# A first batch in another order, fewer loads in stage one, one joint root, and the first two routed tiles loaded in stage one

**Profiler page.** One profiled execution on the slowest core, in us unless ns is written; L12 is line 12 of the kernel. 1 busy time (PEld: TensorE's weight loads), 2 busy tenths in 40 slices (PEclk: granted clock), 3 DMA queues, 4 the chain that ended last, 5 costly groups with the idle time before them and its releaser, 6 DMA issues. The chain is left out here.

```text
span 1381.6 us, 21915 instructions
## 1 busy us (share of the span) xinstructions
PE 1166.5 (84%) x7861; PEld 1016.1 (74%) x7861; DVE 962.2 (70%) x2367; ACT 805.1 (58%) x1390; POOL 347.3 (25%) x319
## 2 busy tenths in 40 slices
PE   1544698797897897897987988779999999999996
PEld 1323476576676676676775777679999999999996
DVE  3674569568568667676686466178888888888883
ACT  1312355445554553553554434379999999999994
POOL 5302142041041041131221202013333333333332
PEclk9765799999999999999999997879999999999998
DMA  5010000000001011011000102088888888888882
GB/s 169 8 34 27 16 32 31 31 32 31 32 32 50 13 62 32 13 50 31 28 20 16 40 4 106 27 268 229 226 229 226 221 211 230 217 219 223 225 229 24
DMA packets 141774, 136.15 MB, mean 99 GB/s; under 512 B 48682, under 2 KB 127668, under 8 KB 141668
## 3 DMA queue, kind: packets, MB, share of 16 engines
q1 hardware_dynamic: 122948, 111.68, 25.7%
q0 software_dynamic: 14304, 18.75, 8.2%
q10 hardware_dynamic: 4416, 4.34, 0.9%
HBM read 109.42 MB, written 25.33 MB: 98 GB/s over the span
## 5 line engine op out<-in xcount | busy, mean ns | idle before, releaser
L1284 DVE TENSOR_TENSOR wlo<-raw,whi 128x512 fp32r<-128x512 f32 x312 | 219.7, 716 | 20.8 <-ACT whi L1237 16.7
L529 ACT ACTIVATE shared_hraw<-bank,b1s 128x512 f32<-128x512 f32 x128 | 88.2, 689 | 193.3 <-PE bank L1037 180.8
L1237 ACT CAST whi<-raw 128x512 fp32r<-128x512 f32 x312 | 191.6, 616 | 15.1 <-DMA raw<-in_L_ffn_W_r_dram 15.1
L1020 PE MATMUL bank<-whs,shared_hhi 128*128 128x256 f32 x512 | 150.2, 293 | 50.0 <-DVE shared_hlo L755 50.0
L1209 PE MATMUL bank<-xhi,whi 128*128 128x256 f32 x624 | 176.0, 282 | 6.9 <-DVE wlo L1284 6.9
L1189 PE MATMUL bank<-whi,hhi 128*128 128x256 f32 x624 | 179.7, 288 | 0.0
L1189 PE MATMUL bank<-whi,hlo 128*128 128x256 f32 x624 | 176.4, 283 | 0.0
L1209 PE MATMUL bank<-xlo,whi 128*128 128x256 f32 x624 | 176.3, 283 | 0.0
L1209 PE MATMUL bank<-xhi,wlo 128*128 128x256 f32 x624 | 176.1, 282 | 0.0
L755 DVE TENSOR_TENSOR shared_hlo<-shared_hraw,shared_hhi 128x512 fp32r<-128x512 f32 x128 | 89.9, 706 | 122.4 <-ACT shared_hhi L532 119.4
L1189 PE MATMUL bank<-wlo,hhi 128*128 128x256 f32 x624 | 175.0, 281 | 0.0
(11 more groups left out here) (263 smaller groups left out, 2697.9 us busy)
## 6 DMA issues: line engine op xcount, KB each, us to landing
raw<-in_L_ffn_W_r_dram SPq DMA_DIRECT2D x78, 1024.0 KB, 5.4
xt<-sorted_tokens SPq DMA_DIRECT2D x39, 260.0 KB, 2.8
xb<-in_x_dram SPq DMA_DIRECT2D x8, 512.0 KB, 4.3
cb<-in_ctx_dram SPq DMA_DIRECT2D x8, 512.0 KB, 3.7
xr<-in_x_dram SPq DMA_DIRECT2D x8, 512.0 KB, 3.5
out_dram<-base ACTq DMA_DIRECT2D x8, 512.0 KB, 3.1
sorted_tokens<-chunk SPq DMA_DIRECT2D x9, 260.0 KB
out_dram<-yt,token POOLq DMA_INDIRECT x78, 4.0
```

The source lines that it names most:

```text
L529: nc.scalar.activation(hraw[:, k % NHB, :], up_bank[k % 2][:, :], ACT.Gelu, bias=b1s[:, k // M, k % M:k % M + 1]).then_inc(gelu_done, 1)
L1020: last = mm(down_bank[j // 2][:, (j % 2) * D:(j % 2 + 1) * D], h[:, k % NHB, j * P:(j + 1) * P], w[:, e, wsl], start=k == 0 and t == 0 and ...
L1237: nc.scalar.copy(whi[i][:, psl], raw[i][:, psl]).then_inc(t_whi, 1)
L1284: nc.vector.tensor_tensor(wlo[i][:, psl], raw[i][:, psl], whi[i][:, psl].bitcast(fp32), ALU.subtract).then_inc(t_wlo, 1)
```

**Old kernel.**

| what | us |
|---|---|
| median of three runs | 1380.26 |
| lowest, highest run | 1378.24, 1380.6 |
| the profiled execution's own time | 1384.11 |
| its span in the trace | 1381.6 |
| TensorE busy in the span | 1166.5 (84%) |
| VectorE busy | 962.2 (70%) |
| ScalarE busy | 805.1 (58%) |
| TensorE busy in 0 to 140 us | 55.9 |
| TensorE busy in 220 to 720 us | 429.7 |
| TensorE busy in 940 to 1381.6 us | 430.5 |

**Reference program.**

```python
x = x + mlstm(q=layernorm(x), k=ctx, v=ctx)    # 8 batches of 512 tokens, width 256, 8 heads
u = layernorm(x)
x = x + ffn(u)

def mlstm(q, k, v):                  # per batch
    ig = [q, k, v] @ igate_w.T + igate_b ; fg likewise
    cs = cumsum(log_sigmoid(fg))
    log_D = where(causal, cs[s] - cs[t] + ig[t], -inf)
    D = exp(log_D - max(log_D))
    C = (q @ k.T / sqrt(32)) * D
    h = (C / (max(|sum(C)|, exp(-max_log_D)) + 1e-6)) @ v
    return layernorm(h) * ln_scale

def ffn(u):                          # 2 shared experts, top 2 of 8 routed ones, hidden 1024
    expert(g, W1, b1, W2, b2) = gelu(rmsnorm(u) * g @ W1 + b1) @ W2 + b2
    scores = sigmoid(u @ centroids)
    gk, i = top_k(scores, 2) ; gk = gk / sum(scores)
    return u + sum of shared experts + sum_k gk * routed expert i_k
```

**Patch.** The load queue keeps only x and the context in the first part, and the gates' weights and biases come in four broadcast loads instead of twelve; the weights follow after the barrier, in two groups. GpSimd's fill of the selection rows waits for the first q. START puts the weight steps beside the first gate chain and leaves out the second batch's front. A list of its own for batch 0, FIRST, puts that front between units. The two roots that follow each other, of the layer norm and of the RMS norm, become one joint root. The shared scale g_s goes into the weights' split instead of into unT, so hand_over has no scaling. The buffers of tiles 0 and 1 lie where the first stage can fill them (big, qcT), and their loads are issued as soon as the tables are known and the scatters have landed. An idle product has a definition, and no list has its step.

```diff
+        big = [sb(whole, "big_0", [P, 2 * WN]), sb(whole, "big_1", [P, 2 * WN])]
+        qcT = sb(whole, "qcT", [P, 2 * KD, S])
+        raw = big
...
+        def tile_loads(sp, n, first, second):
+
+            i = n % 2
+            e = sp.value_load(tile_expert[0:1, n:n + 1], min_val=0, max_val=NE - 1)
+            at = sp.value_load(tile_at[0:1, n:n + 1], min_val=0, max_val=NE * RR)
+            first()
+            sp.dma_start(xt[i][:, :, :], xs_v[bass.ds(at, 1)].rearrange("n p j d -> (n p) j d")).then_inc(t_x[i], 16)
+            sp.dma_start(raw[i][:, 0:WN].rearrange("p (k h) -> p k h", k=KD),
+                         w1_v[bass.ds(e, 1)].rearrange("e p k h -> (e p) k h")).then_inc(t_w1[i], 16)
+            sp.dma_start(raw[i][:, WN:2 * WN].rearrange("p (m d) -> p m d", m=M),
+                         w2_v[bass.ds(e, 1)].rearrange("e p m d -> (e p) m d")).then_inc(t_w2[i], 16)
+            second()
+            with nc.allow_non_contiguous_dma(reason="a bias column per hidden chunk"):
+                sp.dma_start(b1[i][:, :], b1_v[bass.ds(e, 1)].rearrange("e p m -> (e p) m")).then_inc(t_b1[i], 16)
...
-                for n in range(PIECES - 1):
-                    sp.dma_start(slots_w[n], w_piece(n)).then_inc(s_wload, 16)
-                with nc.allow_non_contiguous_dma(reason="small transposed vectors"):
-                    sp.dma_start(lnsc[:, :], ln_scale.rearrange("(o d) -> o d", o=1).to_broadcast([P, D])).then_inc(s_load, 16)
-                    sp.dma_start(cent[:, :, :], centroids.rearrange("(k p) e -> p k e", p=P)).then_inc(s_load, 16)
-                    sp.dma_start(gs_col[:, :], g_s.rearrange("(k p) -> p k", p=P)).then_inc(s_load, 16)
-                    for e in range(NS):
-                        sp.dma_start(b1s[:, e, :], b1_s[e, :].rearrange("(m p) -> p m", p=P)).then_inc(s_load, 16)
...
-                    for r in range(NR):
-                        sc.dma_start(gw_nat[IG + r * NH:IG + (r + 1) * NH, :], ig_w).then_inc(s_gate, 16)
-                        sc.dma_start(gw_nat[FG + r * NH:FG + (r + 1) * NH, :], fg_w).then_inc(s_gate, 16)
-                    for r in range(NR):
-                        sc.dma_start(ig_bias[r * NH:(r + 1) * NH, :], ig_b.rearrange("(h o) -> h o", o=1)).then_inc(s_gate, 16)
-                        sc.dma_start(fg_bias[FG + r * NH:FG + (r + 1) * NH, :], fg_b.rearrange("(h o) -> h o", o=1)
-                                     ).then_inc(s_gate, 16)
-
+                    for at, w in ((IG, ig_w), (FG, fg_w)):
+                        sc.dma_start(gw_nat[at:at + HR, :], w.unsqueeze(0).to_broadcast([NR, NH, 3 * D])).then_inc(s_gate, 16)
+                    for dst, v in ((ig_bias[0:HR, :], ig_b), (fg_bias[FG:KE, :], fg_b)):
+                        sc.dma_start(dst, v.rearrange("(r h o) -> r h o", r=1, o=1).to_broadcast([NR, NH, 1])).then_inc(s_gate, 16)
...
-        START = "S F 0 w w 0 w w F 1 w w 1 w w 2 w w 2 w w 3 w w 3 w w T T T V V V W X g r r c".split()
+        START = "f f f f w w w f w w w f w w w S w w w 0 w w 0 w w 1 1 2 2 3 3 T T T V V V W X".split()
+        FIRST = ("H U g U g U g U g U g U g U S 0 U 0 U A 1 U F 1 Q 2 U F 2 B U P 3 U 3 D U G T E T T U R V U V V R W X C").split()
         ORDER = "S 0 H 0 U A 1 U F 1 U Q 2 U F 2 B U P 3 U 3 D U G T E U T U T U R V U V U V U R U W U X C U".split()
-        assert ORDER.count("U") == U and START.count("w") == PIECES
+        assert ORDER.count("U") == U and FIRST.count("U") == U and START.count("w") == PIECES
...
-            for _ in parts["front"](0):
-                pass
             backs, fronts, routes = {}, {}, {}
             for b in range(-1, B):
                 k = 0
-                for step in START if b < 0 else ORDER:
+                for step in START if b < 0 else FIRST if b == 0 else ORDER:
...
+                with nc.allow_non_contiguous_dma(reason="small transposed vectors"):
+                    sp.dma_start(gs_col[:, :], g_s.rearrange("(k p) -> p k", p=P)).then_inc(s_gs, 16)
+                for n in range(PE_W):
+                    sp.dma_start(slots_w[n], w_piece(n)).then_inc(s_wload, 16)
+                for n in range(PE_W, PIECES - 1):
+                    sp.dma_start(slots_w[n], w_piece(n)).then_inc(s_wload_1, 16)
+                with nc.allow_non_contiguous_dma(reason="small transposed vectors"):
+                    sp.dma_start(lnsc[:, :], ln_scale.rearrange("(o d) -> o d", o=1).to_broadcast([P, D])).then_inc(s_load, 16)
+                    sp.dma_start(cent[:, :, :], centroids.rearrange("(k p) e -> p k e", p=P)).then_inc(s_load, 16)
+                    for e in range(NS):
+                        sp.dma_start(b1s[:, e, :], b1_s[e, :].rearrange("(m p) -> p m", p=P)).then_inc(s_load, 16)
...
+                sp.wait_ge(s_scat, 16 * TOPK * J * B)
+                sp.wait_ge(tables_known, 1)
+                for n in range(2):
+                    tile_loads(sp, n, lambda: None, lambda: None)
...
+                pool.wait_ge(q_ready, 1)
                 nc.gpsimd.memset(spare[:, 0:J * NH * P], 0.0).then_inc(s_const, 1)
...
+                    if n % PE_W < KD * HID // S:
+                        k = n % PE_W // (HID // S)
+                        nc.scalar.activation(piece(whs, n), slots_w[n], ACT.Copy, scale=gs_col[:, k:k + 1]).then_inc(s_whs, 1)
+                    else:
+                        nc.scalar.copy(piece(whs, n), slots_w[n]).then_inc(s_whs, 1)
...
-                    sc.wait_ge(xraw_ready, b + 1)
+                    sc.wait_ge(unT_ready, b + 1)
                     nc.scalar.copy(xhs[:, :, :], unT[:, :, :]).then_inc(xhs_ready, 1)
...
+                def newton(own, square, product, v, root):
+
+                    own.done(ts(root.bitcast(i32), v.bitcast(i32), -0.5, float(0x5F3759DF), ALU.mult, ALU.add))
+                    for _ in range(3):
+                        own.done(tt(square, root, root, ALU.mult))
+                        own.done(stt(product, square, -0.5, v, ALU.mult, ALU.mult))
+                        own.done(stt(root, product, 1.5, root, ALU.add, ALU.mult))
+
                 def rsqrt(own, v, e, nw):
 
                     own.done(ts(nw[:, 2, :], v, e, None, ALU.add))
-                    own.done(ts(nw[:, 3, :].bitcast(i32), nw[:, 2, :].bitcast(i32), -0.5, float(0x5F3759DF),
-                                ALU.mult, ALU.add))
-                    for _ in range(3):
-                        own.done(tt(nw[:, 0, :], nw[:, 3, :], nw[:, 3, :], ALU.mult))
-                        own.done(stt(nw[:, 1, :], nw[:, 0, :], -0.5, nw[:, 2, :], ALU.mult, ALU.mult))
-                        own.done(stt(nw[:, 3, :], nw[:, 1, :], 1.5, nw[:, 3, :], ALU.add, ALU.mult))
+                    newton(own, nw[:, 0, :], nw[:, 1, :], nw[:, 2, :], nw[:, 3, :])
...
                     own.done(ts(f[:, 2, :], att_bank[3][FG:KE, :], fg_bias[FG:KE, :], 0.0, ALU.add, ALU.min))
+                    yield
                     dve.wait_ge(logsig_ready, b + 1)
-                    yield
                     own.done(tt(f[:, 2, :], f[:, 2, :], f[:, 0, :], ALU.subtract))
...
                     moments(own, x1, bn6, mv)
-                    rsqrt(own, mv[:, :, 1], LN_EPS, nw)
-                    yield
-                    own.done(normed(hh, x1, mv, nw))
-                    own.done(tt(nw[:, 0, :], nw[:, 3, :], nw[:, 3, :], ALU.mult))
-                    own.done(tt(nw[:, 4, :], nw[:, 0, :], mv[:, :, 1], ALU.mult))
-                    rsqrt(own, nw[:, 4, :], RMS_EPS, nw)
+                    ts(roots[:, 2, 0, :], mv[:, :, 1], LN_EPS, None, ALU.add)
+                    own.done(ts(roots[:, 2, 1, :], mv[:, :, 1], 1.0 + RMS_EPS, LN_EPS * RMS_EPS, ALU.mult, ALU.add))
+                    newton(own, *(roots[:, n, :, :].rearrange("p r j -> p (r j)") for n in range(4)))
                     yield
                     if b > 0:
                         dve.wait_ge(s_scat, 16 * TOPK * J * b)
                     for j in range(J):
-                        last = ts(un[:, j, :], hh[:, j, :], nw[:, 3, j:j + 1], None, ALU.mult)
+                        last = ts(un[:, j, :], x1[:, j, :], mv[:, j, 0:1], roots[:, 3, 1, j:j + 1], ALU.subtract, ALU.mult)
                     last.then_inc(un_ready, 1)
-                    own.done(nc.vector.reciprocal(nw[:, 4, :], nw[:, 3, :]))
+                    yield
+                    for j in range(J):
+                        ts(hh[:, j, :], x1[:, j, :], mv[:, j, 0:1], roots[:, 3, 0, j:j + 1], ALU.subtract, ALU.mult)
+                    own.done(nc.vector.reciprocal(roots[:, 4, 0, :], roots[:, 3, 1, :]))
+                    own.done(tt(nw[:, 4, :], roots[:, 4, 0, :], roots[:, 3, 0, :], ALU.mult))
...
-                    dve.wait_ge(unT_ready, b + 1)
-                    dve.wait_ge(logit_done, b + 1)
-                    for k in range(KD):
-                        last = ts(unT[:, k, :], unT[:, k, :], gs_col[:, k:k + 1], None, ALU.mult)
-                    last.then_inc(xraw_ready, 1)
```

(115 more changed lines are left out.)

**Effect.** Change in run time: -2.9%.

| | before | after |
|---|---|---|
| median, us | 1380.43 | 1339.93 |
| lowest to highest of four runs | 1378.24 to 1383.44 | 1338.57 to 1341.0 |
| ratio, 95% interval | | 0.9705, 0.9684 to 0.9725 |
| span in the trace | 1381.6 | 1337.6 |
| VectorE busy | 962.2 | 939.9 |

The time lies 3.9 us above the forecast of 1336 us and inside its range. The terms are another matter.

What follows compares the result with a forecast made beforehand. It took the dependent chain to bound the opening, and batch 0's order as the largest term. Gains before the first unit, at hand-overs and at the tile stage summed to 47 us, cut to 44: 1336 us, 8 in 10 within 1318 to 1354.

Steps and rivals of the forecast that it cites:

- The opening: Start to the first batch's logits, where only the dependent chain was said to set the time: -17 us.
- the barrier (8): First statistics, at 18.07 us behind the load queue, come at about 10 us with two loads ahead: -8 us.
- the fill (4): GpSimd's fill comes after q, so the first root's small steps no longer slow from 0.16 to 0.95 us: -4 us.
- The weight steps: Opening: six weight steps placed inside the first gate chain give back about 4 us of the gain.
- From the state to the logits: First batch: ten fewer weight steps and no second batch's norm save about 5 us, the joint root 4.
- the order of batch 0: Batch 0's logits to next hand-over: units beside the second batch's front; some 120 us instead of 136, -16 us.
- The steady batches: Later hand-overs lose unT's scaling, VectorE has 3.5 us less per batch: -10 us in all.
- 4 off the chain to un: First batch, ahead of the units: the joint root shortens the chain to un by 4 us.
- The tile loads: Start of the tile stage: loading tiles early takes about 4 us off the 9.22 us wait before xT.
- the 3 us that the forecast had cut for the clock: Whole kernel: the summed gain of 47 us was cut to 44 for a lower clock.

**Why the sum was right and its largest term wrong.**

- Main cause of the gain, 1380.43 to 1339.93 us. Two groups of parts carry it, each shown by undoing it. With the weights' loads ahead of the first barrier again, GpSimd's fill beside the first root and the first tiles' loads late, the kernel's span rises by 16.8 us (ratio 0.9831 where the change has 0.9705); with two roots in series and the scale on unT it rises by 19.9 us (0.9858). They were not undone in one kernel; side by side they make 36.7 of the 44.0 us between the traces, and by ratio 0.0279 of 0.0295.
- The opening, up to the first batch's logits, was forecast at -17 us and measured at -17.6. The step that computes q began 12.9 us earlier (13.79 against 26.65), as the barrier (8) and the fill (4) were priced. The weight steps, moved inside the gate chain, were to give back 4 us; from q to the state it took 7.1 us more. Of this 2.05 us are the gates' products (3.64 to 5.69 us), whose cause is open: their granted clock is 1.00 in both traces, and with the scale on unT they took 3.64 us again. Another 1.3 us are the state's products (4.36 to 5.65 us), at a granted clock of 0.50 against 0.67. That leaves 3.8 us for the weight steps. From the state to the logits 11.8 us went, where 9 were forecast.
- The failed step: the order of batch 0, forecast at -16 us, is worth nothing. The forecast put 120 us from its logits to the next hand-over (the copy that brings a batch to the units) by taking the idle TensorE as free room for units; it took 135.0, after 138.5 before. With the old order put back the ratio was 0.9692, against 0.9705, and the second hand-over came 2.6 us earlier. That stretch is a chain over four engines, not a store of TensorE time. From the logits to the next state it took 29.5 us without units and 47.7 with seven, while the rest lost only 10.5. The 47.7 us also hold the second batch's layer norm, which without the list was done ahead of the logits and cost 5.1 us there. Of the 18.2 us 12.1 lie before the gate chain's first copy on ScalarE, where VectorE waited 4.39 us for the first unit's gelu and then computed that norm. Over the whole stretch ScalarE loaded tables six times instead of twice, and TensorE's granted clock was 0.80, against 0.63 without the units. At the other end the units ran out: the last one's products ended at 216.2 us, 19.2 us before the hand-over, and from 221 to 236 us TensorE was busy for 8.0 of 15 us. How the 18.2 us divide between waits, tables, clock and the fixed order is not shown.
- The steady batches, forecast at -10 us, gave -15.0 in five, 3.0 us each. VectorE had 2.5 us less per batch to do (346.7 to 334.4 us in five), where 3.5 were counted; TensorE's waits for hlo, the low part of a unit's gelu output, went from 39.0 to 22.6 us, and those for xls, the low part of its input, from 5.2 to none. Joint root and scaling-free hand-over partly stand in for one another: without one of them the period was 95.84 or 95.93 us, without both 97.18, where the change has 95.59 and the kernel before 98.59. These are means over batches of unequal length, so the prices of one part alone are no more than rough. The last 1.4 us a period are not accounted for; in the kernel without both, the moved yield is all that is left of the change inside a steady batch.
- Much of the root's price falls into batch 0: with two roots in series 7.4 of the 9.9 us were lost by the second hand-over. By the first logits it was only 1.6 us, where the forecast took 4 off the chain to un. That the price is high there because few units cover the root is not shown.
- The tile loads, forecast at -4 us: 4.8 us between the traces, 3.7 by undoing. The gain ends at the next wait, 5.45 us for gr_col.
- The tile stage itself ended 3.3 us sooner, not forecast. With late tile loads it took 472.3 us against 473.8, so these loads are not the reason; it stays open, and may belong to the execution that was profiled, as the traces differ by 44.0 us and the medians by 40.5.
- Why the sum held: in the traces the missing 12.6 us of the order were made good by 5 us in the steady batches, 3.3 in the tile stage, the other small surpluses and the 3 us that the forecast had cut for the clock. That is luck in the parts, not skill in the largest one. Not undone by itself were the weight steps beside the gate chain, the four gate loads and the moved yield.

**What to carry to other kernels.**

Idle time of the largest engine on a latency-bound chain isn't free room: what is put there in a fixed order lengthens the chain by its own waits and table loads, so price the chain with the filler in it, by the same stage elsewhere in the trace. Where two shortenings serve the same path, undo them alone and together before giving either a price. Issue only what the first chain needs ahead of a barrier, and look for the next small load that takes over the wait.

**What the runs showed of the hardware.**

- GpSimd's fill beside VectorE's root made steps of 0.16 us take 0.95 (at 25.58 us with the fill undone, against 0.16 at 13.19 us); moved behind q, it went beside the head masks, four of which took 4.09 us instead of 2.89. The Trainium skill, SBUF — State Buffer, section "SBUF: two separate sides", says that the port pair which VectorE and GpSimd share is an exclusive lock for a whole instruction; the trace agrees in that single steps stretch to about the length of one GpSimd copy (four in 4.01 us).
- A change of ScalarE's table set took 1.30 us, from 125.31 to the next function's start at 126.61. The Trainium skill, ScalarE: Activation LUTs, section "What ACT_TABLE_LOAD costs", gives 1283 ns for the load, which agrees, and a drain to 2.66 us in all, which these rows don't show; the measurement decides.
- TensorE's granted clock fell back soon after a long busy stretch: after 30.26 us of idle products its next transposes and logits ran at a granted clock of 1.00 (105 to 109.4 us), and the first unit's products, behind waits of 1.16 and 1.48 us, took 0.63 us at 0.50 (111 to 114 us), where they take 0.40 at full clock.
